# Three stack buffers, loaded two steps ahead by six wide transfers, in an attention with heads of 8

**Trace summary.** How to read it: one execution, slowest core, us unless ns; L and a number is a source line. 1 busy time by engine, 2 the same in 40 slices (tenths; PEclk the granted TensorE clock), 3 DMA queues, 4 the chain that set the end, 5 groups by cost and what they waited for, 6 DMA issues and landing times. The chain is left out here.

```text
span 3915.1 us, 43442 instructions
## 1 busy us (share of the span) xinstructions
PE 2939.1 (75%) x15328; PEld 1642.7 (42%) x15328; DVE 2237.4 (57%) x5802; ACT 1519.8 (39%) x2292; POOL 848.0 (22%) x684
## 2 busy tenths in 40 slices
PE   5877798999998777766557577659658857677777
PEld 3777742333332677754222323437225522222223
DVE  4788765666666888824634343124553346565663
ACT  3544454555554654432133234223222223333334
POOL 1566500000000565535000000343014160000000
PEclk7988999999999988888677778779778866676668
DMA  4000000000000000021111110231012121111010
GB/s 145 1 1 1 1 22 1 1 0 1 0 1 12 1 1 1 1 74 39 40 22 16 23 13 14 76 113 43 8 58 59 34 48 21 18 13 13 13 14 17
DMA packets 76361, 96.00 MB, mean 25 GB/s; under 512 B 24318, under 2 KB 59947, under 8 KB 74116
## 3 DMA queue, kind: packets, MB, share of 16 engines
q1 hardware_dynamic: 69044, 81.19, 8.8%
q0 software_dynamic: 7104, 12.05, 1.0%
HBM read 73.44 MB, written 32.35 MB: 27 GB/s over the span
## 5 line engine op out<-in xcount | busy, mean ns | idle before, releaser
L2183 PE MATMUL banks<-sq,pr_e 128*128 128x128 f32 x4096 | 523.8, 296 | 170.8 <-DVE pr_e L2385 170.8
L2183 PEld LDWEIGHTS banks<-sq,pr_e 128*128 128x128 f32 x4096 | 518.8, 212 | 176.9 <-issue 176.9
L2311 POOL TENSOR_TENSOR pr_pair<-pr_sims 128x1024 f32<-128x1024 f32 x256 | 481.0, 1910 | 351.0 <-DVE pr_e L2385 350.3
L891 PE MATMUL banks<-as_stack 72*128 72x512 bf16 (+3 forms) x768 | 289.9, 418 | 309.3 <-DMA as_stack<-pieces_k 206.6
L1197 DVE TENSOR_REDUCE as_mx<-banks 128x1 f32<-128x512 f32 (+3 forms) x512 | 290.2, 586 | 330.5 <-PE banks L894 255.3
L2277 ACT ACTIVATE banks<-pr_pair,pr_shift 128x1024 f32<-128x1024 f32 x256 | 283.3, 1114 | 328.5 <-DVE pr_e L2385 273.7
L578 ACT ACTIVATE a_e<-banks,a_shift,a_length 128x1024 f32<-128x1024 f32 x256 | 294.4, 1200 | 250.3 <-PE banks L450 250.3
L2385 DVE SCALAR_TENSOR_TENSOR pr_e<-pr_pair,pr_best,banks 128x1024 f32<-128x1024 f32 x256 | 317.9, 1272 | 46.6 <-ACT banks L2277 44.5
L1092 ACT ACTIVATE as_e<-as_clipped 128x1024 f32<-128x1024 f32 (+7 forms) x256 | 171.4, 680 | 326.6 <-DVE as_clipped L1262 326.5
L891 PEld LDWEIGHTS banks<-as_stack 72*128 72x128 bf16 x768 | 83.6, 111 | 504.0 <-DVE as_mx L1197 192.6
L1092 ACT ACTIVATE as_e<-banks 128x1024 f32<-128x1024 f32 (+7 forms) x256 | 160.8, 649 | 327.3 <-PE banks L928 326.0
(11 more groups left out here) (372 smaller groups left out, 4779.4 us busy)
## 6 DMA issues: line engine op xcount, KB each, us to landing
as_stack<-pieces_q SPq DMA_DIRECT2D x144, 64.0 KB
as_stack<-pieces_k SPq DMA_DIRECT2D x144, 64.0 KB
m_w<-m_w SPq DMA_DIRECT2D x4, 2048.0 KB
m_back<-m_got SPq DMA_DIRECT2D x24, 256.0 KB, 4.3
m_w<-m_w SPq DMA_DIRECT2D x4, 1504.0 KB
m_sent<-m_empty SPq DMA_DIRECT2D x2, 2535.0 KB, 29.0
m_w<-m_w SPq DMA_DIRECT2D x2, 1664.0 KB
m_sent<-m_empty SPq DMA_DIRECT2D x2, 1560.0 KB, 12.8
```

What stands on the lines that cost most here:

```text
L891: mm = nc.tensor.matmul(k.bank[:, 4 + n % 2, 0:hi - lo], stack[0:TERMS * DH, u, q_of, g, t * P:end], stack[0:TERMS * DH, u, k_of, g, lo:hi ...
L2183: mm = nc.tensor.matmul(k.bank[:, 4 + ec // 4, (ec % 4) * P:(ec % 4 + 1) * P], e[:, u, h, ec * P:(ec + 1) * P], diag[:, u, h, :], start=h ...
L2311: g.tensor_tensor(pair[:, h % RING], a, b, ALU.add).then_inc(s("pairs"), 1)
```

**Starting point.**

| what | value |
|---|---|
| measured time, median of 3 | 3907.64 us (3900.96 to 3909.58) |
| the profiled execution's own time | 3916.86 us |
| its span | 3915.1 us |
| mean granted TensorE clock | 0.828 of full |
| PE / DVE / ACT / POOL busy | 75% / 57% / 39% / 22% |
| stack transfers | 288 of 64 KB, 18 a stack, 0.30 us each to issue |
| first transfer of the second stack issued, its row scores start | 1953.02, 1973.46 us |
| maxima loads of two neighbouring steps, first stage | 2011.74, 2082.52 us |
| the same, second stage | 3310.61, 3392.62 us |
| fills of rows 96 to 127, per buffer and side | 3.5 us on POOL |

**Reference program.**

```python
# first: RMS norm and rotation of q and k, plain softmax
q, k = _rope(_rms_norm(q, q_norm_w), _rms_norm(k, k_norm_w), cos, sin)
attn = jnp.einsum('bhqd,bhkd->bhqk', q, k) * scale
attn = jax.nn.softmax(jnp.where(causal, -jnp.inf, attn), axis=-1)
...
# second: clipped and smoothed softmax
a = jnp.clip(a, -100.0, 100.0)
e = jnp.exp(a - jnp.max(a, axis=-1, keepdims=True))
p = e / (jnp.sum(e, axis=-1, keepdims=True) + 1e-06) + 1e-08
return p / jnp.sum(p, axis=-1, keepdims=True)
```

**Patch.** A stack has three buffers instead of two, and the load of step li+2 is requested when step li begins; two stacks are requested at the start. The pieces lie in DRAM by batch, with the features of a group ordered by feature and then head, so that a row of a stack is 8 KB in one run: three transfers for the queries (one piece repeated three times) and three for the keys. The weights, the rotation and the sum over a head's features are permuted to match. Two tiles of the second stage move into shared ones to make room.

```diff
-        self.pieces = [... (3, P, N) ...]
+        self.pieces = [... (B, 3, P, T) ...]
...
-    KL = 16 * 2 * TERMS
+    KL = 16 * 2 * PIECES
+    STACKS = 3
-        stack = k.sb(ctx, "as_stack", [P, 2, 2, HG, T], BF16)
+        stack = k.sb(ctx, "as_stack", [P, STACKS, 2, HG, T], BF16)
...
-            later = k.sb(ctx, "as_later", [P, JT, P])
-            clipped = k.sb(ctx, "as_clipped", [P, 2, T])
+            later = k.sq[:].rearrange("p c n -> p (c n)")[:, 0:JT * P].rearrange("p (j m) -> p j m", j=JT)
+            clipped = k.std[:].rearrange("p c n -> p (c n)").rearrange("p (a t) -> p a t", a=2)
...
-                def load_stack(li, u):
-                    grp, b = li % GROUPS, li // GROUPS
-                    for term in range(TERMS):
-                        for z, p in ((q_of, term // PIECES), (k_of, term % PIECES)):
-                            view = k.pieces[z][p].rearrange("(q g r) t -> q r g t", q=GROUPS, g=HG)
-                            sp.dma_start(stack[term * DH:(term + 1) * DH, u, z],
-                                         view[ds(grp, 1), :, :, ds(b * T, T)].rearrange("a r g t -> (a r) g t"))\
-                                .then_inc(s("stack_loaded"), 16)
+                def load_stack(li):
+                    u = li % STACKS
+                    grp, b = li % GROUPS, li // GROUPS
+                    rows = slice(grp * P // GROUPS, (grp + 1) * P // GROUPS)
+                    for a in range(PIECES):
+                        lo = a * PIECES * DH
+                        one = k.pieces[q_of][b, a, rows].rearrange("(r g) t -> r (g t)", g=HG).unsqueeze(0)
+                        sp.dma_start(stack[lo:lo + PIECES * DH, u, q_of].rearrange("p g t -> p (g t)"),
+                                     one.broadcast_to([PIECES, DH, HG * T])).then_inc(s(f"stack_loaded_{li % 2}"), 16)
+                        each = k.pieces[k_of][b, :, rows].rearrange("a (r g) t -> a r (g t)", g=HG)
+                        sp.dma_start(stack[lo:lo + PIECES * DH, u, k_of].rearrange("p g t -> p (g t)"), each)\
+                            .then_inc(s(f"stack_loaded_{li % 2}"), 16)
...
                 def step(li, u, first=False, last=False):
+                    if li + 2 < STEPS8:
+                        sp.wait_ge(s("mixed"), (li + i0) * JT)
+                        load_stack(li + 2)
                     if not last:
-                        sp.wait_ge(s("mixed"), (li + i0) * JT)
-                        load_stack(li + 1, 1 - u)
-                    if not last:
-                        move_max(li + 1, 1 - u)
+                        move_max(li + 1)

                 store_pieces(0, HALF)
                 sp.wait_ge(s("stack_ready"), rep + 1)
-                load_stack(0, 0)
+                load_stack(0)
+                load_stack(1)
                 store_pieces(HALF, UNITS)
-                move_max(0, 0)
+                move_max(0)
...
                 g_.memset(stack[64:96], 0.0)
-                for u in range(2):
+                for u in range(STACKS):
                     g_.memset(stack[96:128, u, q_of], 0.0)
                     r = g_.memset(stack[96:128, u, k_of], 1.0)
                 r.then_inc(s("stack_ready"), 1)
...
+SPREAD = np.arange(P).reshape(GROUPS, HG, DH).transpose(0, 2, 1).reshape(P)
...
-        m[name + "_win"] = w.T
+        m[name + "_win"] = np.concatenate([w[:P][SPREAD], w[P:2 * P][SPREAD], w[2 * P:]]).T
```

More of the change, by code:

```diff
@@ L28 @@
 NEG = -1.0e30
-(IDENT, MEAN, ONES8, TRI, ONES, ROT, MASKN, MASKT, REV, SELH) = range(10)
-NCONST = 10
+(IDENT, MEAN, ONESQ, ONES8, TRI, ONES, ROT, MASKN, MASKT, REV, SELH) = range(11)
+NCONST = 11
 PH, PK, TOPK = 8, 32, 16
@@ L81, in __init__ @@
         self.peer_keys = self.sb(top, "peer_keys", [P, 2 * PH * PK])
-        self.pieces = [nc.dram_tensor(f"pieces_{z}", (3, P, N), BF16, kind="Internal").ap() for z in "qk"]
+        self.pieces = [nc.dram_tensor(f"pieces_{z}", (B, 3, P, T), BF16, kind="Internal").ap() for z in "qk"]
         self.maxima = nc.dram_tensor("maxima", (3, 4 * T), BF16, kind="Internal").ap()
@@ L801, in store_pieces @@
                         sp.wait_ge(s("pieces"), u0 + n + 1)
-                        sp.dma_start(k.pieces[z][:, :, c * CH:(c + 1) * CH].rearrange("a p t -> p a t"), piece[:, n % 2])\
+                        b, half = divmod(c, NC // B)
+                        sp.dma_start(k.pieces[z][b, :, :, half * CH:(half + 1) * CH].rearrange("a p t -> p a t"), piece[:, n % 2])\
                             .then_inc(s(f"pieces_stored_{n % 2}"), 16)
@@ L805, in store_pieces, with move_max @@
                         sp.wait_ge(s(f"pieces_stored_{par}"), 8 * (u0 + hi))
-                def load_stack(li, u):
+                def load_stack(li):
+                    u = li % STACKS
                     grp, b = li % GROUPS, li // GROUPS
-                    for term in range(TERMS):
-                        for z, p in ((q_of, term // PIECES), (k_of, term % PIECES)):
-                            view = k.pieces[z][p].rearrange("(q g r) t -> q r g t", q=GROUPS, g=HG)
-                            sp.dma_start(stack[term * DH:(term + 1) * DH, u, z],
-                                         view[ds(grp, 1), :, :, ds(b * T, T)].rearrange("a r g t -> (a r) g t"))\
-                                .then_inc(s("stack_loaded"), 16)
-                def move_max(li, u):
+                    rows = slice(grp * P // GROUPS, (grp + 1) * P // GROUPS)
[7 more added lines that the diff above has]
+                            .then_inc(s(f"stack_loaded_{li % 2}"), 16)
+                def move_max(li):
+                    u = li % STACKS
                     sp.wait_ge(s("mpieces"), li + i0 + 1)
@@ L854, in meansq @@
                         pe.wait_ge(s("std"), n - 1)
-                    nc.tensor.matmul(k.bank[:, 2 + n % 2, :], k.c(ONES8), k.sq[:, n % 2, :], start=True, stop=True)\
+                    nc.tensor.matmul(k.bank[:, 2 + n % 2, :], k.c(ONESQ), k.sq[:, n % 2, :], start=True, stop=True)\
                         .then_inc(s("meansq"), 1)
@@ L887, in row_scores @@
                     if n == 0:
-                        pe.wait_ge(s("stack_loaded"), KL * (li + i0) + KL)
+                        pe.wait_ge(s(f"stack_loaded_{li % 2}"), KL * ((li + i0) // 2 + 1))
                     if n >= 2:
                         pe.wait_ge(s("max"), (li + i0) * NS + n - 1)
-                    mm = nc.tensor.matmul(k.bank[:, 4 + n % 2, 0:hi - lo], stack[0:TERMS * DH, u, q_of, g, t * P:end],
-                                          stack[0:TERMS * DH, u, k_of, g, lo:hi], start=True, stop=True)
+                    mm = nc.tensor.matmul(k.bank[:, 4 + n % 2, 0:hi - lo], stack[0:TERMS * DH, li % STACKS, q_of, g, t * P:end],
+                                          stack[0:TERMS * DH, li % STACKS, k_of, g, lo:hi], start=True, stop=True)
                     if hi == end:
@@ L911, in floors @@
                         mm = nc.tensor.matmul(SIDE[:, c * CH:(c + 1) * CH], maxsel[0:MAXROW + PIECES, :],
-                                              stack[0:MAXROW + PIECES, u, q_of, g, c * CH:(c + 1) * CH], start=True, stop=True)
+                                              stack[0:MAXROW + PIECES, li % STACKS, q_of, g, c * CH:(c + 1) * CH], start=True, stop=True)
                     mm.then_inc(s("minus_max"), 1)
@@ L925, in scores @@
                         lo = max(c * CH, j * P)
-                        nc.tensor.matmul(out[:, lo:(c + 1) * CH], stack[0:MAXROW + PIECES, u, k_of, g, j * P:(j + 1) * P],
-                                         stack[0:MAXROW + PIECES, u, q_of, g, lo:(c + 1) * CH], start=True, stop=True)
+                        nc.tensor.matmul(out[:, lo:(c + 1) * CH], stack[0:MAXROW + PIECES, li % STACKS, k_of, g, j * P:(j + 1) * P],
+                                         stack[0:MAXROW + PIECES, li % STACKS, q_of, g, lo:(c + 1) * CH], start=True, stop=True)
                     nc.tensor.matmul(out[:, j * P:(j + 1) * P], k.ident16[:], k.maskt16[:],
@@ L1150, in _ @@
                     vec.memset(maxsel[96:128], 1.0)
+                norm_dve(k, dve, L)
+                if not rope:
                     vec.memset(later[:, JT - 1, :], 0.0).then_inc(s("floor_ready"), 1)
-                norm_dve(k, dve, L)
                 if rope:
@@ L2451, in constants @@
     c[:, MEAN] = 1.0 / D
+    c[:, ONESQ] = (i // 32 == j // 32) & (i % HG == j % HG)
     c[:, ONES8] = i // 8 == j // 8
@@ L2456, in constants @@
     c[:, ROT] = np.where((i == j + half) & (j % DH < half), -1.0, 0.0) + np.where((i == j - half) & (j % DH >= half), 1.0, 0.0)
+    c[:, ROT] = c[SPREAD][:, ROT][:, SPREAD]
     c[:, MASKN] = np.where(j > i, NEG, 0.0)
@@ L2469, in constants @@
     rope = np.stack([np.tile(np.cos(angle), (P // half, 1)), np.tile(np.sin(angle), (P // half, 1))], axis=1)
-    return c, vec, rope.reshape(P, 2 * T)
+    return c, vec, rope[SPREAD].reshape(P, 2 * T)
 def group_heads(w):
@@ L2504, in layout @@
```

(2 more changed lines are left out.)

**Estimate beforehand.** The prediction put TensorE's in-order waits for late-requested stacks on the path. Removing 206.6 us, plus 14 for the clock, minus 14 for VectorE's copy and 10 for the starts, gave 197 us less: 3907.6 to 3711 us, range 3678 to 3745.

**Outcome.** Change in run time: -4.8%.

The changed kernel takes 3719.70 us (median of 4, 3714.63 to 3729.01) where the kernel before takes 3908.61 us (median of 4): ratio 0.9515, 95% interval 0.9482 to 0.9549, so 189 us less. A stage starts at different times in the two traces, so stretches are compared by their lengths.

The account below looks back on a forecast made before the run.

Parts of the forecast that it names:

- the whole 206.6 us: Steps of both small-head attention stages: requesting the stack one step earlier removes all 14 TensorE waits, 206.6 us less.
- The clock: TensorE after each stack wait in both stages: less idleness returns 1 us a step, 14 us less.
- VectorE's copy of the sums: Steps of both stages: the copy, hidden in the wait so far, comes into view, about 1 us each, 14 us more.
- The starts: Start of each stage: longer rows move two stacks in about one's time, but longer fills cost 10 us for both.
- The part for the fill: Second stage's start: the third buffer needs 6.9 us more large fill and 7.0 us small, so loading starts some 9 us later.
- The way to a slower kernel: Stack loads: badly spread transfers take over 90 us, each step waits some 20 us more, about 4190 us; chance of slower 0.02.
- Terms of -206.6, -14, +14 and +10 us: Whole kernel: waits removed, higher clock, VectorE's copy exposed and later starts, together 197 us less.

**Why the prediction was right, and where its terms were off.**

- **The main cause.** Before, each step of the two small-head attentions requested its next stack of queries and keys when it began, and TensorE, which has the work in program order, stood still until it landed: 14 waits of 206.6 us in all. With the stack requested a step earlier no such wait is left. That alone, with the old narrow transfers and the old layout, gave 3731.3 us and a ratio of 0.9508 to the kernel before, where the whole change gave 3719.7 us and 0.9515. The wide transfers alone, with the late request, gave 0.9926. The prediction took off the whole 206.6 us, and this step held: the stages are as much shorter as the waits were long, and more.
- **The clock, mis-sized.** The prediction credited 1 us a step, 14 us, for a higher clock, from the 4.7 us at the lower level that followed one wait. Measured: the seven steps of the first stage became 164.2 us shorter where 122.9 us of waits were removed, 41.3 us beyond; the granted clock of that stretch rose from 0.74 to 0.96 (between the two levels of 1.2 and 2.4 GHz: mostly the upper). With the early request alone, and with the second stack requested behind the piece stores, the same steps gave 32.7 and 34.3 us beyond the waits, at 0.92 and 0.93. The wait that the prediction had read was the mildest of the seven: behind it the lower level lasted 4.6 us, behind the other six 10.0 or 15.5 us (masks of 0.32 us still at 2049.07, where work had resumed at 2033.57), and the mean clock from 2033.5 to 2082.5 us was 0.73. In the second stage the gain was small: TensorE was busy 7.5 us less. That idleness is the cause was shown by filling it: 90 extra matmuls before each of the seven waits of the first stage, the request left late, raised the clock to 0.97 and took 18 to 20 us off the kernel although they added work. The Trainium skill, "TensorE: Matmul & The Clock Gate", section "HAM oscillation — how this bites in real kernels", says that waits for DMA within a matmul loop let the array fall back to its lower clock; the traces here agree (masks of 0.31 us after 17.05 and after 6.2 us of idleness, 0.22 us after 1.2 us).
- **VectorE's copy of the sums, a step that failed.** The prediction charged 14 us because the copy had been hidden in the wait. In the traces it is still hidden, as one step of each stage shows. In the first stage it lies under the load of the maxima: it starts at 2042.91 and lasts 1.23 us, and TensorE starts at 2044.02, when the maxima land. In the second it ends at 3176.44, and VectorE's next work starts at 3176.85, when ScalarE's result is there. What did grow in the second stage are TensorE's waits for VectorE's maxima, from 51.6 to 60.1 us, and for its clipping, from 13.4 to 20.9 us, and the steps got 74.4 us shorter for 83.7 us of waits. That the net loss of 9.3 us is near the 14 us charged is chance.
- **The starts, the costliest step that failed.** The prediction said that the longer rows should move two stacks in about the time of one before, so that both starts together would cost 10 us, nearly all of it for the longer fill. They cost 28.3 us, 5.7 and 22.6. With the second stack requested behind the piece stores the starts were 5.5 and 15.1 us shorter, and the kernel 3698.9 us (ratio 0.9434). A stack moves at some 80 GB/s instead of 60, far from twice as fast. The part for the fill was right: 7.5 to 7.8 us remain in the second stage without the second stack, where loading was expected to start 9 us later. The way to a slower kernel, transfers so badly spread that a stack takes over 90 us, did not come: the stack requested at 1958.54 us had moved by about 1975.6, some 17 us, against 20.4 us before (1953.02 to 1973.46).
- **The sum.** Terms of -206.6, -14, +14 and +10 us stand against -206.6, some -41, +9 and +28 us, and the rest of the program was 8 us longer, in the profiled execution, which was 202.3 us shorter. The clock gave 27 us more than credited and the starts cost 18 us more than charged. These errors nearly cancel, and that the measured 189 us lie 8 us from the predicted 197 us is in part luck.

**What to carry to other kernels.**

When an engine that executes in order waits for a transfer in every step, request it one step earlier before making it faster: the early request gave 4.9% here, the faster transfer 0.7%. Count what the wait does to TensorE's clock as well, from the granted clock of the whole stretch and from every wait, not from the instructions behind one: in the first stage it was a quarter to a third of the wait again (33 to 41 us for 122.9), in the second much less. And look at where the first requests of a deeper prefetch stand in their queue: a load that nobody needs yet, in front of stores that a chain waits for, cost 21 us in two starts (3719.7 against 3698.9 us).

**What the runs showed of the hardware.**

- Useless work can pay: 630 extra matmuls made the kernel 0.5% faster (0.9933 to 0.9972) by keeping the clock at its upper level. Covering only some 13 us of each wait (60 matmuls) and leaving 4.0 us of idleness on average gained nothing that can be measured (0.9969 to 1.0008).
- Transfers three times as large (192 instead of 64 KB) with rows four times as long moved the same bytes at some 80 instead of 60 GB/s, with the DMA engines less busy, not more (0.1 to 0.2 instead of 0.5).
- SyncE's issue of one such transfer took 0.68 us instead of 0.30 us, so six took 4.4 us (from 1958.54) where 18 had taken 6.1 us (from 1953.02): a third of the transfers, some 70% of the issue time.
- Once TensorE worked again, its clock came back after very different times: behind waits of 16.4 to 19.3 us the masks were still at the lower level 4.6, 10.0 or 15.5 us later, and the same wait of 17.05 us was followed once by 4.6 us and once by 10.0 us.
